# Values' product of an attention stage as three fp32r passes, behind the keys' product

**Trace summary.** The page is one execution under the profiler, slowest core; times in us unless marked ns, Lnnn a source line. Parts: engine busy times, 40 slices in busy tenths (PEclk is TensorE's granted clock), DMA queues, the critical chain, the costliest instruction groups (busy, mean ns, idle before and its releaser), DMA issues.

```text
span 660.2 us, 16531 instructions
## 1 busy us (share of the span) xinstructions
PE 624.2 (95%) x6320; PEld 565.5 (86%) x6320; DVE 555.0 (84%) x1157; ACT 386.7 (59%) x697; POOL 232.7 (35%) x431
## 2 busy tenths in 40 slices
PE   4799999999999999796999999999999999999977
PEld 3678888888888887686989999999999999999975
DVE  4476878888888888754999999999999999999994
ACT  2226353536353536527877777777777777777640
POOL 1155757565656566720222112122222221101110
PEclk9779999999999999898899999999999999999989
DMA  8472222121212111003333333444444433333430
GB/s 255 111 303 76 68 61 88 52 94 51 95 49 97 49 55 40 14 10 123 65 70 76 72 69 71 86 88 89 89 88 88 89 69 64 62 64 66 81 79 13
DMA packets 25683, 53.30 MB, mean 81 GB/s; under 512 B 3782, under 2 KB 14320, under 8 KB 24928
## 3 DMA queue, kind: packets, MB, share of 16 engines
q1 hardware_dynamic: 19744, 33.56, 15.9%
q0 software_dynamic: 5184, 18.88, 15.7%
q10 hardware_dynamic: 704, 0.19, 0.2%
HBM read 28.87 MB, written 4.85 MB: 51 GB/s over the span
## 4 chain that ended last, share of the span: by engine, by line
PE 51%; ACT 2%; DVE 1%; issue 1%; DVEq 0%; ACTq 0%
PE ps_o L1457 10%; PE ps_s L217 5%; PE ps_s L218 5%; PE ps_s L216 5%; PE ps_s L1446 5%; PE ps_yl L216 3%; PE ps_yl L218 3%; PE ps_yl L217 3%; PE ps_o L1431 3%; PE ps_o L1433 3%; PE ps_o L1432 3%; PE ps_x L259 1%; PE ps_x L260 1%; PE ps_x L261 1%; PE ps_x L248 1%
## 5 line engine op out<-in xcount | busy, mean ns | idle before, releaser
L1188 POOL DMA_DIRECT2D coef<-pair x36 | 31.8, 882 | 254.1 <-DVE pair L1252 214.3
L604 POOL TENSOR_TENSOR diag<-nident,mx 112x448 bf16<-112x448 f32 x88 | 85.0, 988 | 32.6 <-DVE mx L698 32.6
L1388 ACT ACTIVATE epair<-pair,neg_lse 128x1024 f32<-128x1024 f32 x76 | 81.2, 1141 | 17.8 <-DVE neg_lse L1231 17.8
L1239 DVE TENSOR_TENSOR pair<-sims 128x1024 f32<-128x1024 f32 x76 | 91.3, 1224 | 0.0
L1457 PE MATMUL ps_o<-up,wT 128*128 128x256 f32 x304 | 71.5, 390 | 5.0 <-DVE wT L1283 5.0
L865 ACT ACTIVATE kT<-ps_x,bk 128x112 f32<-128x112 f32 x44 | 13.2, 350 | 102.8 <-PE ps_x L1010 102.8
L1457 PEld LDWEIGHTS ps_o<-up,wT 128*128 128x128 f32 x304 | 59.4, 196 | 14.6 <-DVE wT L1283 5.5
L1341 ACT ACTIVATE gate<-ps_s,bg 128x256 f32<-128x256 f32 (+1 forms) x80 | 30.5, 469 | 53.6 <-PE ps_s L218 53.6
L698 DVE TENSOR_REDUCE mx<-ps_s 112x4 f32<-112x448 f32 x88 | 49.9, 610 | 3.3 <-PE ps_s L963 2.6
L216 PE MATMUL ps_yl<-hfT_hi,down_lo 128*128 128x256 f32 (+1 forms) x160 | 47.1, 294 | 5.4 <-ACT silu L1352 5.4
L1252 DVE SCALAR_TENSOR_TENSOR pair<-pair,best,epair 128x1024 f32<-128x1024 f32 x38 | 48.6, 1279 | 0.0
(11 more groups left out here) (153 smaller groups left out, 1946.5 us busy)
## 6 DMA issues: line engine op xcount, KB each, us to landing
coef<-pair POOLq DMA_DIRECT2D x36, 512.0 KB, 5.0
xT<-in_xT SPq DMA_DIRECT2D x22, 336.0 KB, 4.4
xin<-in_x SPq DMA_DIRECT2D x22, 336.0 KB, 4.7
hx<-h_dram SPq DMA_DIRECT2D x19, 128.0 KB, 3.8
hr<-h_dram SPq DMA_DIRECT2D x19, 128.0 KB, 3.4
h_dram<-h SPq DMA_DIRECT2D x21, 111.0 KB
out<-hr SPq DMA_DIRECT2D x18, 128.0 KB, 1.9
down<-in_down SPq DMA_DIRECT2D x1, 1024.0 KB, 7.7
```

Source lines behind the costliest of these rows:

```text
L604: pool.tensor_tensor(diag[0:C, heads, :], nident[:, :].unsqueeze(1).to_broadcast([C, HB, C]), mx[:, heads].unsqueeze(2).to_broadcast([C, H ...
L1239: dve.tensor_tensor(pair[:, n, :, :], sims[:, t % 2, 0, n, 0:XR].unsqueeze(2).to_broadcast([128, XR, NK]), sims[:, t % 2, 1, n, :].unsquee ...
L1388: act.activation(epair[:, n, :, :], pair[:, n, :, :], ACT.Exp, bias=neg_lse[:, n:n + 1]).then_inc(q["epair_ready"], 1)
```

**Timings so far.**

- median of 3 runs: 662.14 us (659.61 to 664.42)
- the profiled execution: 662.02 us, span 660.2 us
- mean granted TensorE clock: 0.974
- TensorE busy: 624.2 us, 95%
- VectorE busy: 555.0 us, 84%
- ScalarE busy: 386.7 us, 59%
- GpSimd busy: 232.7 us, 35%

**Reference program.**

```python
y = jnp.einsum('bnp,pd->bnd', _layernorm(patches), lin_w) + lin_b     # embedding
h = _layernorm(y) ... + pos_embedding
x = _layernorm(h)
q = jnp.einsum('bsd,ed->bse', x, Wq) + bq                             # D = 256, 16 heads
k = jnp.einsum('bsd,ed->bse', x, Wk) + bk
v = jnp.einsum('bsd,ed->bse', x, Wv) + bv
h = h + softmax(q k^T / sqrt(D_K)) v Wo^T + bo
...
q = (hidden_states @ Wq).reshape(b, t, 2, H, RET // 2)                # experts
sim = jnp.einsum('btphn,hkpn->pbthk', q, keys)                        # Wq and keys are folded into simw
```

**Change tried.** The values' product (two matmuls in fp32, one for each half of the 256 features) becomes six matmuls in fp32r: tokens and weights are each split into hi and lo. ScalarE copies the transposed tokens a second time, to fp32r (`hnT_hi`), and VectorE subtracts (`split_hn`), once for each tile; the weights are split once (`round_wv`, `low_wv`). TensorE does the keys' product ahead of the values' product. The raw weights wv and simw move to memory that is used again later, and the subtraction for simw_lo (`low_simw`) moves from the last rounds to the round of tile 0.

```diff
@@ -396,6 +398,8 @@
             hb = sa("hb", [C, 2, D])
             hn = sa("hn", [C, D])
             hnT = sa("hnT", [128, KD, C])
+            hnT_hi = sa("hnT_hi", [128, KD, C], F32R)
+            hnT_lo = sa("hnT_lo", [128, KD, C], F32R)
             kT = sa("kT", [128, KD, C])
             q_eo = sa("q_eo", [128, KD, 2, C])
             v_eo = sa("v_eo", [C, 2, H // 2, 6 * DK])
@@ -760,6 +768,19 @@
                                       bv[:, :].rearrange("p (h e d) -> p h e d", e=2, d=DK),
                                       ALU.add).then_inc(v_ready, 1)
 
+                def low_wv():
+                    dve.wait_ge(wv_hi_ready, 1)
+                    dve.tensor_tensor(wv_lo[:, :, :], wv[:, :, :], wv_hi[:, :, :],
+                                      ALU.subtract).then_inc(wv_lo_ready, 1)
+
+                def split_hn(t, j, u):
+
+                    dve.wait_ge(hnT_hi_ready, t + 1)
+                    if late(t, 1):
+                        dve.wait_ge(v_ps, t)
+                    dve.tensor_tensor(hnT_lo[:, :, :], ps_y[:, 0:KD * C].rearrange("p (k c) -> p k c", k=KD),
+                                      hnT_hi[:, :, :], ALU.subtract).then_inc(hnT_lo_ready, 1)
+
                 def low_simw():
 
                     dve.wait_ge(simw_hi_ready, 1)
@@ -784,6 +805,8 @@
                         aggregate(st2_ready, mv2, st2, mv2_ready, t2, u2)
                     if has(0):
                         row_max(*tile_at(j, u, 0), 1, 4)
+                    if has(1):
+                        split_hn(*tile_at(j, u, 1))
                     if has(0) and not has(1):
                         split_hfT(dve, 0)
                     if has(-1):
@@ -808,8 +831,11 @@
                         for v in range(4):
                             aggregate_f(dve, v)
                         low_wide(0, down_lo, down, down_hi)
+                    if has(2) and not has(1):
+                        low_wv()
+                    if has(0) and not has(-1):
+                        low_simw()
                     if has(1) and not has(2):
-                        low_simw()
                         low_wide(1, wu_lo, wu, wu_hi)
                     if has(0) and not has(1):
                         low_wide(2, wg_lo, wg, wg_hi)
@@ -855,6 +881,14 @@
                     act.wait_ge(hnT_ps, t + 1)
                     act.activation(hnT[:, :, :], ps_y[:, 0:KD * C].rearrange("p (k c) -> p k c", k=KD),
                                    ACT.Copy).then_inc(hnT_ready, 1)
+                    if late(t, 1):
+                        act.wait_ge(v_ps, t)
+                    act.activation(hnT_hi[:, :, :], ps_y[:, 0:KD * C].rearrange("p (k c) -> p k c", k=KD),
+                                   ACT.Copy).then_inc(hnT_hi_ready, 1)
+
+                def round_wv():
+                    act.wait_ge(w_a, n_loads_a)
+                    act.activation(wv_hi[:, :, :], wv[:, :, :], ACT.Copy).then_inc(wv_hi_ready, 1)
 
                 def copy_k(t, j, u):
                     if not late(t, 1):
@@ -890,6 +924,8 @@
                         if not late(tile_at(j, u, 3)[0], 1):
                             round_weights()
                             round_simw()
+                    if has(2) and not has(1):
+                        round_wv()
                     if has(1):
                         copy_hnT(*tile_at(j, u, 1))
                         copy_k(*tile_at(j, u, 1))
@@ -995,16 +1031,21 @@
                                   start=False, stop=True).then_inc(st_ps, 1)
 
                 def project_v(t, j, u, late_y):
+                    pe.wait_ge(hnT_lo_ready, t + 1)
+                    if not late(t, 1):
+                        pe.wait_ge(wv_lo_ready, 1)
+                    pe.wait_ge(y_ready, late_y)
+                    for k in range(KD):
+                        pe.matmul(ps_l[0:C, 0:D], hnT_hi[:, k, :], wv_lo[:, k, :], start=k == 0, stop=False)
+                        pe.matmul(ps_l[0:C, 0:D], hnT_hi[:, k, :], wv_hi[:, k, :], start=False, stop=False)
+                        i = pe.matmul(ps_l[0:C, 0:D], hnT_lo[:, k, :], wv_hi[:, k, :], start=False, stop=k == KD - 1)
+                    i.then_inc(v_ps, 1)
+
+                def project_k(t, j, u):
+
                     pe.wait_ge(hnT_ready, t + 1)
                     if not late(t, 1):
                         pe.wait_ge(w_a, n_loads_a)
-                    pe.wait_ge(y_ready, late_y)
-                    for k in range(KD):
-                        i = pe.matmul(ps_l[0:C, 0:D], hnT[:, k, :], wv[:, k, :], start=k == 0, stop=k == KD - 1)
-                    i.then_inc(v_ps, 1)
-
-                def project_k(t, j, u):
-
                     for m in range(KD):
                         for k in range(KD):
                             i = pe.matmul(ps_x[:, m * C:(m + 1) * C], wk[:, k, m * 128:(m + 1) * 128], hnT[:, k, :],
@@ -1083,8 +1124,8 @@
                     if has(0):
                         scores(*tile_at(j, u, 0))
                     if has(1):
+                        project_k(*tile_at(j, u, 1))
                         project_v(*tile_at(j, u, 1), t2 + 1 if has(2) else NA)
-                        project_k(*tile_at(j, u, 1))
                     if last:
                         pe.wait_ge(v_ready, NA)
                         pe.wait_ge(wide_lo, 1)
```

More of the change, by code:

```diff
@@ L162, in vit_tower @@
             lin_w = sp_("lin_w", [128, KP, D])
+            wv = sp_("wv", [128, KD, D])
+            simw = sp_("simw", [128, KD, 2 * PH * NK])
             lin_f = sp_("lin_f", [128, KP, D])
@@ L366, in vit_tower @@
             wk = sa("wk", [128, KD, D])
-            wv = sa("wv", [128, KD, D])
+            wv_hi = sa("wv_hi", [128, KD, D], F32R)
+            wv_lo = sa("wv_lo", [128, KD, D], F32R)
             wo = sa("wo", [128, KD, D])
@@ L371, in vit_tower @@
             mask_b = sa("mask_b", [128, 2 * C + 2 * HB * C], BF16)
-            simw = sa("simw", [128, KD, 2 * PH * NK])
             nident = sa("nident", [C, C])
@@ L432, in vit_tower @@
             hnT_ready = sem("hnT_ready")
+            hnT_hi_ready = sem("hnT_hi_ready")
+            hnT_lo_ready = sem("hnT_lo_ready")
+            wv_hi_ready = sem("wv_hi_ready")
+            wv_lo_ready = sem("wv_lo_ready")
             k_ps = sem("k_ps")
```

**After the run.** Change in run time: +0.9%.

The changed kernel took 667.87 us, the median of 6 runs (662.58 to 668.48), against 660.87 us before (6 runs): ratio 1.009, 95% interval 1.0053 to 1.0127. Run again beside the experiments, it took 666.94 us against 661.53 us: 1.0074, interval 1.0043 to 1.0106. Over the two comparisons the change makes the kernel slower by 5.4 to 7.0 us.

The account below looks back on a forecast made before the run. TensorE and VectorE were both taken as nearly full in the first stage, with VectorE closing the round. 662.1 + 7.2 (subtraction) - 1.2 (simw_lo) = 668.1 us; predicted 668 us, range 661 to 673 us.

Parts of the forecast that it names:

- Who closes the round: First stage: VectorE closes the round with copy v_eo, ending at 173.19 us; the next embedding's first weight load starts at 173.25 us.
- TensorE's saving of 0 to 0.25 us a tile: Values' product on TensorE: six split matmuls take 0.72 us against 0.74 us; the saving only lengthens TensorE's wait for v_eo.
- ScalarE's second copy: First stage, ScalarE: the added copy of the tokens falls into idle time; no cost was charged.
- The subtraction's price of 0.4 us in each of 18 rounds: VectorE's queue ahead of v_eo: one more 128x224 subtraction out of PSUM, 0.32 to 0.45 us a round, 7.2 us in all.
- The move of simw_lo: Its 1.22 us subtraction leaves the last rounds, where VectorE delays row maxima, for tile 0's round, where VectorE waits: about -1.2 us.
- The startup: Start of the kernel: the extra splits there were taken as zero.
- The rival forecast: TensorE closes the round, the subtraction hides: 0.25 us over 22 tiles plus 1.2 us gained, 655.4 us; faster by over 1%: 0.12.

**Why the prediction was right, and where a term was mis-sized.**

The main cause is shown: the subtraction for the tokens' rest, which stands in VectorE's queue once a round, between the row maxima and the copy of the values that the next embedding waits for. Taken out of the changed kernel, it gave back 6.7 us (666.94 to 660.26 us), 5.3 us of it in the stage's 18 rounds; put alone into the kernel before, with ScalarE's copy that it needs, it cost 5.3 us (661.53 to 666.78 us). With the measured 667.87 us the forecast of 668 us and slower by a little held, and so did its mechanism. That the sum met the time within 0.2 us is luck: it charged 7.2 us for the subtraction, which is too much, took off 1.2 us for a move that gave nothing, and left out the clock.

- **Who closes the round.** It was said that VectorE does, because the embedding's first weight load started 0.06 us after the copy of the values. Right: after the change that load starts 0.05 us after the copy, and its idle time grew from 0.19 us to 0.64 us. VectorE's stretch from the first row maximum to the copy of the values grew from 7.10 to 7.42 us, and the rest of the round did not grow (4.08 and 4.05 us).
- **TensorE's saving of 0 to 0.25 us a tile is worth nothing.** The two products take 1.58 us instead of 1.73 us, 0.15 us less. Without the subtraction but with all of TensorE's changes the 18 rounds took 199.47 us against 200.08 us, so of 18 x 0.15 = 2.7 us at most 0.6 us came through, and none in the 13 middle rounds (144.96 us against 144.95 us). Beside a longer VectorE queue it may count for something: with the subtraction alone, and the products as before, the 18 rounds took 206.41 us against 204.75 us with the whole change.
- **ScalarE's second copy was said to fall into idle time.** Right: with that copy kept and only the subtraction left out, the round was back at its old length.
- **The subtraction's price of 0.4 us in each of 18 rounds was too high.** This is a mis-sized term. The operation lasts 0.38 us, but the next one starts 0.30 us behind its start. The 13 middle rounds grew by 0.32 us each, the lower end of the forecast's 0.32 to 0.45 us, and the last two of the 18 together did not grow. In all the 18 rounds grew by 204.75 - 200.08 = 4.7 us, and leaving the subtraction out shortened them by 5.3 us, 0.29 us each; the forecast was 7.2 us. The Trainium skill's page "VectorE: DVE Perf Modes", section "The TRN2 errata — SBUF-src ops pay a fixed extra latency per instruction", gives (N+151)/0.96 ns for an fp32 tensor_tensor add, stated there as holding for N of 512 and 2048. Taken to N = 224, that is 391 ns as an estimate by that page, and the traces show 0.38 us for the subtraction and 0.39 us for the operation of the same size (`oT`); the traces agree with it on the duration. What the full queue paid here was nearer the distance of the starts, 0.30 us.
- **The move of simw_lo, the 1.22 us subtraction for the product of two experts' weights, out of the last rounds was put at -1.2 us.** This step failed. It was said that VectorE delays the row maxima there and with them the round. VectorE does, but the round does not wait for it: TensorE's transposition in that round waits 1.48 us for ScalarE's norm (`hf`), and it starts 4.00 us behind the residual's addition both in the kernel before and with simw_lo moved alone. After the whole change it is 9.26 us from there to the next addition against 9.27 us before, though the maxima start 1.13 us earlier. The stretch from the last of the 18 rounds to the stage's last weight split (`wd_lo`) did lose 0.7 us after the whole change, but 0.46 us of it lies in the round ahead of that of simw_lo, and 0.3 us ahead of that transposition. Moved alone, simw_lo gave nothing that ten executions can show (1.0011, 0.9988 to 1.0033). That it costs nothing in the round of tile 0, where VectorE waits for TensorE, was right.
- **The startup was taken as zero.** In its own work it may be, but TensorE's clock was left out of the forecast. The kernel before at a mean granted clock of 0.974 took 663.8 us, the changed one 667.5 us: 3.7 us, close to the 4.7 us of the rounds less the 0.7 us behind them. The rest of the 5.4 to 7.0 us between the medians goes with the clock: 11 of 17 executions of the changed kernel, and 7 of 25 of the kernel before, had a clock of 0.974 or less. The split is rough, as at 0.971 the two kernels differ by 5.7 us, with a single execution of the kernel before. Where in those executions TensorE stood at 1.2 GHz, and whether the change brings it about, stays open: both profiles of the changed kernel have clocks of 0.982 and 0.984.

The rival forecast, 655.4 us with TensorE closing the round, is refuted by the kernel without the subtraction, which has all of TensorE's savings: it came only to 660.26 us, and its middle rounds were no shorter than before.

**What to carry to other kernels.**

Splitting an operand moves work from TensorE to the engine that subtracts. In a software pipeline see first whose queue closes the round: 0.15 us saved on an engine that waits is worth nothing, 0.30 us added to the one that it waits for is paid in every round. Count an added operation from its start to the next one's start, not by its duration. And before work is moved out of a round, find the operation that the round really waits for: here 1.22 us of VectorE's time left a round in which TensorE waited for ScalarE, and nothing was gained.

**What the runs showed of the hardware.**

The subtraction shifted a conflict between VectorE and GpSimd without making it cheaper or dearer for VectorE. It concerns two VectorE operations of the norm that follow each other, `yw` and `h`. Before the change yw took 0.47 us and h took 0.98 us (in other rounds 0.26 us of idle time and 0.81 us); after it yw takes 0.99 us and h 0.48 us, and with only the subtraction left out of the changed kernel it is 0.47 and 0.98 us again. The sums, from the start of yw to the end of h, are 1.55 us before and 1.56 us after. The lines before, then GpSimd's line in the same round after:

```profile
180.08 2.08 POOL L604 TENSOR_TENSOR diag<-nident,mx 112x448 bf16<-112x448 f32 x2
...
180.90 0.47 DVE L741 SCALAR_TENSOR_TENSOR yw<-y,mv,ln_w 112x256 f32<-112x256 f32 x1
...
181.64 0.81 DVE L751 SCALAR_TENSOR_TENSOR h<-yw,rstd,pos_add 112x256 f32<-112x256 f32 x1 [0.26 <-DVE yw L741]
...
179.88 1.82 POOL L612 TENSOR_TENSOR diag<-nident,mx 112x448 bf16<-112x448 f32 x2
```

After the change GpSimd's operation ends at 181.70 us, and yw, started at 181.00 us, ends at 181.99 us, 0.29 us later; before, h ended 0.29 us behind the same GpSimd operation (182.45 against 182.16 us). Of these two VectorE operations with two SBUF inputs, the one that meets GpSimd's is the long one. The Trainium skill's page "SBUF — State Buffer", section "SBUF: two separate sides", calls the shared port pair "an **exclusive lock**, not a bandwidth split"; these times agree with that, though no run here took GpSimd's operation away.

The changed kernel's time moved by 6 us along with the granted clock (662.4 us at 0.984, 668.5 us at 0.971), as much as the whole change. A single profile can hide the change: here the spans of before and after differ by 0.6 us where the medians differ by 7.0 us.
